# Reordered hand-overs in an attention and expert kernel: first expert's rows, gate rows, value splits

### Which function is being tuned?

```python
A = softmax(Q2 @ K2.T * s) - alpha * softmax(A1)   # Q2, K2, V from x; A1 is the same for all tokens
x = x + A @ V
xprev = concat([shift_state, x[:, :-1]])
xk = x + (xprev - x) * time_maa_k
xr = x + (xprev - x) * time_maa_r
slot = expert * C + position                        # C = 256 tokens for each expert
expert_in = zeros.at[slot].set(xk).reshape(16, 256, 512)
h = square(relu(expert_in @ w_key))
y = (h @ w_value)[slot]
out = x + sigmoid(xr @ w_recept.T) * y
```

### What was edited?

Four moves of work, and two of smaller size. (1) The load of the first expert's rows stands ahead of the last base store, and reads pieces of 512 bytes; key weights of the first expert are read in the order of rows that fits. (2) In each tile but a batch's first and last, the gate row's transposition stands ahead of the next row's three steps, and its split ahead of P^T's split, on ScalarE and VectorE. (3) In a batch's first tile each value split stands ahead of a move of P. (4) The splits of the gate weights stand behind those of z; the token count stands one step earlier.

```diff
--- before.py
+++ after.py
@@ -53,6 +53,8 @@
     out_v = A["out"].rearrange("b (p j) d -> b p (j d)", p=P)
     out_rows = A["out"].rearrange("b s d -> (b s) d")
     wkey_v = A["w_key"].rearrange("e (c p) f -> e p c f", p=P)
+
+    wkey_first = A["w_key"][0].rearrange("(p c) f -> p c f", p=P)
     wval_v = A["w_value"].rearrange("e (k p) d -> e p k d", p=P)
 
     with ExitStack() as ctx:
@@ -436,7 +438,10 @@
             load_residual(1)
 
             def load_unit(e, u):
-                if u < KU:
+                if u < KU and isinstance(e, int) and e == 0:
+                    src = wkey_first[:, :, u * CAP:(u + 1) * CAP]
+                    dst = w_raw[:, u, :].rearrange("p (c f) -> p c f", c=DC)
+                elif u < KU:
                     src = wkey_v[bass.ds(e, 1), :, :, u * CAP:(u + 1) * CAP].rearrange("a p c f -> (a p) c f")
                     dst = w_raw[:, u, :].rearrange("p (c f) -> p c f", c=DC)
                 else:
@@ -450,6 +455,12 @@
                 rows = xk_dram[bass.ds(e * CAP, CAP), :].rearrange("(k s) (c a i) -> a k (s c) i", k=32, a=4, i=32)
                 for a in range(4):
                     sp.dma_start(xrow[32 * a:32 * a + 32, :].rearrange("k (b i) -> k b i", i=32), rows[a]
+                                 ).then_inc(ld_xrow, 16)
+
+            def load_first_rows():
+                rows = xk_dram[0:CAP, :].rearrange("(k s) (a m) -> a k s m", k=32, a=4)
+                for a in range(4):
+                    sp.dma_start(xrow[32 * a:32 * a + 32, :].rearrange("k (s m) -> k s m", m=P), rows[a]
                                  ).then_inc(ld_xrow, 16)
 
             def load_gates(e):
@@ -484,12 +495,12 @@
 
             for u in range(1, UNITS):
                 load_unit(0, u)
+            for q in scattered:
+                sp.wait_ge(q, 16 * NT // 2)
+            load_first_rows()
             wait_x1(sp, B - 1, LATE - 1)
             wait_x1(sp, B - 1, J - 1)
             store_base(B - 1)
-            for q in scattered:
-                sp.wait_ge(q, 16 * NT // 2)
-            load_rows(0)
             sp.wait_ge(r_blocks, 1)
             load_rows(1)
             for k, q in enumerate(g_stored):
@@ -600,7 +611,6 @@
                     act.wait_ge(p_blocks, s + 1)
                     if i == 0:
                         for j in range(J):
-                            p_move(i, j)
                             act.wait_ge(out_done, OUT(b, DC + j) + 1)
                             if j == 0:
                                 if b:
@@ -608,20 +618,23 @@
                                 else:
                                     act.wait_ge(crow_stored, 16)
                             hi(v_hi[:, j, :], out_bank(OUT0 + DC + j), out_hi)
+                            p_move(i, j)
                     else:
                         for m in range(act_moves(i)):
                             p_move(i, m)
+                        if s + 1 >= LAG and i < J - 1:
+                            gate_split(s + 1 - LAG)
                         act.wait_ge(out_done, PV(b, i - 1) + 1)
                     act.wait_ge(p_act, s + 1)
                     act.wait_ge(p_dve, s + 1)
                     for g in range(2):
                         p_hi_part(g)
+                    if i == JH - 1:
+                        z_split(b, 15)
                     if b == 0 and i in WR_AT:
                         wr_split(2 * WR_AT.index(i))
                         wr_split(2 * WR_AT.index(i) + 1)
-                    if i == JH - 1:
-                        z_split(b, 15)
-                    if s + 1 >= LAG and i < J - 1:
+                    if s + 1 >= LAG and i == 0:
                         gate_split(s + 1 - LAG)
 
             for b in range(B):
@@ -768,7 +781,7 @@
 
 
             def slots_beside_first_z(c):
-                if c == 1:
+                if c == 0:
                     count_tokens()
                 elif c == 2:
                     link(nc.vector.memset(rank[:, :, 0, :], 0.0))
@@ -931,9 +944,9 @@
                     dve.wait_ge(p_blocks, s + 1)
                     if i == 0:
                         for j in range(J):
-                            p_move(8 + j)
                             dve.wait_ge(out_hi, HI(b, DC + j) + 1)
                             lo(v_lo[:, j, :], out_bank(OUT0 + DC + j), v_hi[:, j, :], out_free)
+                            p_move(8 + j)
                             if b == 0:
                                 slots_beside_value(j)
                             elif j in (1, 3, 5):
@@ -947,12 +960,16 @@
                         tt(b_row[:], row_ps, b_row[:], ALU.add).then_inc(row_ok, 1)
                     if s == NT - 1:
                         gate_split(L)
+                    if s + 1 >= LAG and i < J - 1:
+                        if i == 2:
+                            dve.wait_ge(row_ok, b + 1)
+                        gate_transpose(s + 1 - LAG)
                     if i and s + 2 >= LAG and s < NT - 2:
                         shifted_rows(s + 2 - LAG)
                     elif s == NT - 1:
                         row_step(L + 3, 0)
-                    if s + 1 >= LAG and i < J - 1:
-                        gate_transpose(s + 1 - LAG)
+                    if s + 1 >= LAG and 0 < i < J - 1:
+                        gate_split(s + 1 - LAG)
                     if i:
                         pv_evacuate(b, i - 1)
                     for g in range(2):
@@ -960,12 +977,12 @@
                     if s == NT - 1:
                         row_step(L + 3, 1)
                         row_step(L + 3, 2)
+                    if i == JH - 1:
+                        z_split(b, 15, 12)
                     if b == 0 and i in WR_AT:
                         wr_split(2 * WR_AT.index(i))
                         wr_split(2 * WR_AT.index(i) + 1)
-                    if i == JH - 1:
-                        z_split(b, 15, 12)
-                    if s + 1 >= LAG and i < J - 1:
+                    if s + 1 >= LAG and i == 0:
                         gate_split(s + 1 - LAG)
 
             for b in range(B):
@@ -977,9 +994,13 @@
 
             def row_blocks(e):
                 dve.wait_ge(ld_xrow, 64 * (e + 1))
-                if not (isinstance(e, int) and e == 0):
-                    dve.wait_ge(t_lo, e)
+                dve.wait_ge(t_lo, e)
                 nc.vector.transpose(row_t[:], xrow[:]).then_inc(r_blocks, 1)
+
+            def first_row_blocks():
+                dve.wait_ge(ld_xrow, 64)
+                nc.vector.transpose(row_t[:].rearrange("p (s c k) -> p s c k", c=DC, k=32),
+                                    xrow[:].rearrange("p (s i c) -> p s c i", c=DC, i=32)).then_inc(r_blocks, 1)
 
             def rows_split(e):
                 dve.wait_ge(t_hi, e + 1)
@@ -1023,7 +1044,7 @@
                 gate_split(n)
                 if n + 2 < NT:
                     shifted_rows(n + 2)
-            row_blocks(0)
+            first_row_blocks()
             rows_split(0)
             for u in range(1, KU):
                 unit_split(0, u)
```

### What did one profiled run look like?

The page is one execution under the profiler, slowest core; times in us unless marked ns, Lnnn a source line. Parts: engine busy times, 40 slices in busy tenths (PEclk is TensorE's granted clock), DMA queues, the critical chain, the costliest instruction groups (busy, mean ns, idle before and its releaser), DMA issues.

```text
span 1037.2 us, 15553 instructions
## 1 busy us (share of the span) xinstructions
PE 1020.9 (98%) x5276; PEld 870.5 (84%) x5276; DVE 720.7 (69%) x934; ACT 549.9 (53%) x964; POOL 520.9 (50%) x422
## 2 busy tenths in 40 slices
PE   8999999999999999999999999999999999999997
PEld 6778878888888888888888888799999999999995
DVE  5786485468575477576467576688888878888873
ACT  4336465346464355454355455376666566666563
POOL 0073355456356365356374478534555444455544
PEclk9999999999999999999999999999999999999999
DMA  7700022411142411143301153799999999999973
GB/s 248 262 20 1 21 74 100 162 41 64 54 170 103 171 34 54 56 177 109 132 28 46 61 166 121 232 287 248 241 271 260 241 263 274 238 261 267 247 223 40
DMA packets 160377, 157.27 MB, mean 152 GB/s; under 512 B 73784, under 2 KB 123448, under 8 KB 158280
## 3 DMA queue, kind: packets, MB, share of 16 engines
q1 hardware_dynamic: 149928, 129.33, 41.7%
q0 software_dynamic: 10400, 27.31, 10.6%
HBM read 115.42 MB, written 41.21 MB: 151 GB/s over the span
## 4 chain that ended last, share of the span: by engine, by line
PE 83%; DVE 4%; issue 1%; DMA 1%; ACT 1%; POOL 0%; SPq 0%; POOLq 0%; DVEq 0%; ACTq 0%
PE ps L1260 27%; PE ps L1262 27%; PE ps L1261 27%; PE ps L1301 1%; DVE xr_part L879 1%; DMA xk_slots<-xk,row_idx 0%; DVE pT_lo L707 0%; DMA xrow<-xk_slots 0%; DVE xr_part L876 0%; DVE ps L855 0%; DVE x L837 0%; PE ps L1391 0%; SPq L452 0%; DVE prob_t L929 0%; DVE neg_max L922 0%
## 5 line engine op out<-in xcount | busy, mean ns | idle before, releaser
L707 DVE TENSOR_TENSOR wu_lo<-w_raw,wu_hi 128x1024 fp32r<-128x1024 f32 x128 | 188.0, 1497 | 26.4 <-ACT wu_hi L522 25.8
L1221 POOL TENSOR_TENSOR h_lo<-hsq,h_hi 128x512 fp32r<-128x512 f32 x64 | 99.3, 1552 | 173.8 <-DVE hsq L1037 173.8
L558 ACT ACTIVATE ps<-prob_t 32x256 f32<-32x256 f32 x368 | 139.3, 379 | 24.0 <-DVE prob_t L929 19.7
L1260 PE MATMUL ps<-xe_hi,wu_hi 128*128 128x256 f32 x512 | 145.6, 284 | 2.4 <-DVE xe_lo L986 2.4
L1262 PE MATMUL ps<-xe_hi,wu_lo 128*128 128x256 f32 x512 | 145.6, 284 | 0.0
L1261 PE MATMUL ps<-xe_lo,wu_hi 128*128 128x256 f32 x512 | 145.6, 284 | 0.0
L522 ACT ACTIVATE wu_hi<-w_raw 128x1024 fp32r<-128x1024 f32 x128 | 129.7, 1047 | 0.0
L592 ACT ACTIVATE prob<-ps,neg_max 128x1024 f32<-128x1024 f32 x32 | 35.7, 1117 | 134.3 <-DVE neg_max L922 134.3
L662 ACT ACTIVATE relu<-ps 128x512 f32<-128x512 f32 x64 | 38.3, 599 | 124.0 <-PE ps L1262 124.0
L1260 PE MATMUL ps<-v_hi,pT_hi 128*128 128x512 f32 x256 | 101.7, 397 | 0.2
L1260 PEld LDWEIGHTS ps<-xe_hi,wu_hi 128*128 128x128 f32 x512 | 99.0, 193 | 3.4 <-issue 2.8
(11 more groups left out here) (189 smaller groups left out, 2368.6 us busy)
## 6 DMA issues: line engine op xcount, KB each, us to landing
w_raw<-in_L_cond_w_key SPq DMA_DIRECT2D x64, 512.0 KB, 7.4
w_raw<-in_L_cond_w_value SPq DMA_DIRECT2D x64, 512.0 KB, 5.7
g_row<-gate_slots SPq DMA_DIRECT2D x16, 514.0 KB, 5.3
x_in<-in_x SPq DMA_DIRECT2D x8, 1024.0 KB, 5.2
x<-in_x SPq DMA_DIRECT2D x4, 2048.0 KB, 9.0
out<-x SPq DMA_DIRECT2D x4, 2048.0 KB, 9.4
xrow<-xk_slots SPq DMA_DIRECT2D x64, 128.0 KB, 6.0
gate_rows<-xr SPq DMA_DIRECT2D x25, 256.0 KB, 2.0
```

The source lines that it names most:

```text
L558: op = nc.scalar.activation(out, in_, ACT.Copy)
L707: tt(out, in_, hi_part.bitcast(F32), ALU.subtract).then_inc(done, 1)
L1221: tt(h_lo[:, 2 * g:2 * g + 2, :].rearrange("p f n -> p (f n)"), hsq[:, g % 2, :], h_hi[:, 2 * g:2 * g + 2, :].rearrange("p f n -> p (f n)" ...
L1260: nc.tensor.matmul(out, l_hi, r_hi, start=start, stop=False)
```

### How long did it take before?

| | |
|---|---|
| time, median of 3 runs (range) | 1038.88 us (1037.11 to 1038.96) |
| profiled execution: its time / its span | 1038.96 us / 1037.2 us |
| TensorE busy | 1020.9 us (98%) |
| VectorE, ScalarE, GpSimd busy | 720.7, 549.9, 520.9 us |
| mean granted TensorE clock | 0.997 of full speed |
| DMA | 157.27 MB, mean 152 GB/s |

### Faster or slower?

New time over old: 0.9954, so close to no change.

The changed kernel takes 1033.69 us (median of 6 runs, 1033.05 to 1035.52) against 1038.84 us before (6 runs): a ratio of 0.9954 with a 95% interval of 0.9944 to 0.9965, or 5.15 us less. The two profiled executions stand 5.9 us apart (spans of 1037.2 and 1031.3 us), a little more than the medians.

What follows compares the result with a forecast made beforehand. TensorE, busy 98% of the span, was taken to bound the kernel, so only its waits or clock matter. Savings of 2.1 + 1.7 + 0.6 + 0.4 + 0.4 = 5.2 us gave 1034 us, range 1031.8 to 1037.2 us.

Steps and rivals of the forecast that it cites:

- wait at the hand-over to the experts: TensorE's largest wait, for the first expert's rows: store behind loads and 512-byte pieces save about 2.1 us.
- clock behind it: Granted clock of 0.59 for 4.2 us after the hand-over's wait: should hold with a short wait, saving 1.7 us.
- the gate row's split: Stage one: splitting the gate row ahead of P^T gives back about 0.6 of its 0.8 us wait.
- the value splits: Stage one, TensorE's 0.6 us of waits for value splits: putting values ahead of moves saves about 0.4 us.
- the token count: Stage one, TensorE's 0.8 us wait for token counts: counting one step earlier saves about 0.4 us.
- The wait and its floor: At the hand-over: ScalarE's gate copy, then xe_hi and xe_lo, set the first expert's start near 666.6 us.
- The rows were to land 4 to 5 us earlier: First expert's rows: with the store behind the loads and 512-byte pieces they land some 4 to 5 us earlier.
- The scores and gate product of the next tile hide it: Stage one: P^T's low part comes some 0.7 us later, but the next tile's TensorE work covers that.
- the feared cost on the later splits of x: Stage one: later splits of x partly pay for the about 0.4 us saved by counting tokens earlier.
- The way to a slower end: Second expert: late store pushes its rows, TensorE waits some 6 us for h_lo, about 1041 us; slower 0.06.

### Why was the prediction right, and where a term was wrong?

The forecast was 1034 us, by five terms: 2.1 us less wait at the hand-over to the experts, 1.7 us of clock behind it, 0.6 us from the gate row's split, 0.4 us from the value splits, 0.4 us from the token count. The median came out at 1033.69 us, 5.15 us below before. The two large terms, at the hand-over, held. The three small ones, of stage one, did not: they came to 1.06 us together in place of 1.4, and 0.88 us came from a move that had no term. That the sum fits so well is luck.

*Main cause: the order of the last base store and the first expert's rows.* Before, the 2 MB store was issued ahead of the last scatter, which took 5.09 us; TensorE then waited 2.41 us for the first expert's low part and ran at a mean granted clock of 0.59 in the 4.2 us behind that wait. With the store behind the loads, the loads were released 2.7 us after the scatter's issue, the wait was 0.30 us and the clock 1.00. The rows' part alone (store behind the loads, and larger pieces), put on the kernel before, took 1035.68 us (3.0 us less); the change without it took 1036.82 us, with the wait at 2.19 us and the clock at 0.61. Moving the store alone, with the old small pieces, cut the wait to 0.18 us, kept the clock, and gained 3.45 us from the first z matmul to the last matmul, against 5.58 us by the whole change; the larger pieces alone left 1.83 us of wait and 0.59 of clock. In the three traces with the store ahead of the loads, the last scatter released them 5.1 to 5.2 us after its issue; in the five with the store behind, 2.7 us after. The Trainium skill ("DMA: Bandwidth & Descriptors", section "Issuing engines are not separate DMA queues") says that DMAs issued from SyncE and from GpSimd run on the same 16 DMA engines and interleave. The traces agree: a store from SyncE slowed GpSimd's scatter from about 2.7 to 5.1 us.

*The wait and its floor: right, but narrowly.* It was said that ScalarE's gate copy would then set the floor and leave about 0.3 us of wait. The chain of the changed kernel goes through that copy at 661.67 us, and the wait is 0.30 us: 2.12 us gained. The rows were to land 4 to 5 us earlier, which was too much: counted from the first z matmul, VectorE began on them 2.2 us earlier with the rows' part alone, and 4.9 us earlier in the changed kernel, of which 1.94 us are the lead of stage one. That VectorE takes 2.03 us for the new transposition in place of 1.25 us was not counted either. In the changed kernel the transposition ended at 662.17 us and the copy at 662.27 us; with the rows' part alone the transposition ended 0.5 us behind the copy, and the wait was 0.84 us.

*The clock: right, a little too large.* From the first expert's first matmul to the last matmul of all the kernel took 360.98 us before and 359.46 us after, 1.52 us in place of 1.7. Before, after 2.41 us without a matmul, the granted clock stood at 0.50 from 669.7 to 672.7 us, the lower of its two levels (1.2 of 2.4 GHz). Matmuls followed each other at 0.21 us there and at 0.12 us at the higher level, less than a factor of two, so the mean of 0.59 overstates the loss. The clock followed the wait in all eight traces: with waits of 1.83, 2.19 and 2.41 us it was 0.59 to 0.61 right behind, with 0.18, 0.30 and 0.84 us it was 1.00.

*The step that failed: the gate row's split ahead of P^T's would give back about 0.6 us.* It gave nothing. With that part undone the changed kernel took 1033.18 us against 1033.69 us with it. TensorE's start at the first gate product came 0.88 us sooner than before, and 11 us later, at the tile behind it, 0.94 us were lost in a wait for P^T's low part. VectorE and ScalarE need about as long as TensorE for a tile, with their loop of maximum, exponential, transposition, moves and splits: near 150 us VectorE began one tile's maximum 11.5 us after the last one's in the changed kernel, and 11.3 us with the gate row's part undone, while TensorE's scores and product with V of a tile take 10.9 us. So VectorE came to P^T's low part of the last tile no sooner with the gate row's part (162.59 us) than without it (162.39 us), though TensorE did. "The scores and gate product of the next tile hide it", as the forecast put it, does not hold where the wait meets the last tile of a batch, which has no scores of the next tile ahead of its product with V. The second loss is one of phase. Near 640 us VectorE's multiplication of the gate row, on the way to the next gate product, took 1.65 us in the changed kernel; its line and those of the two GpSimd operations beside it, from the timelines of the two engines, changed kernel first (start us, us, engine, line, operation):

```profile
637.39 1.65 DVE L892 TENSOR_TENSOR xr_part<-xr_part,mr_row 128x512 f32<-128x512 f32 x1
...
637.21 1.29 POOL L1201 TENSOR_TENSOR late<-x,mk_row 128x512 f32<-128x512 f32 x1
638.45 1.74 POOL L1127 TENSOR_TENSOR dx<-x 128x512 f32<-128x512 f32 x1
```

and of the kernel before:

```profile
639.95 0.93 DVE L879 TENSOR_TENSOR xr_part<-xr_part,mr_row 128x512 f32<-128x512 f32 x1
...
639.04 1.29 POOL L1180 TENSOR_TENSOR late<-x,mk_row 128x512 f32<-128x512 f32 x1
640.30 1.74 POOL L1106 TENSOR_TENSOR dx<-x 128x512 f32<-128x512 f32 x1
```

Before, VectorE's multiplication starts late in one GpSimd operation and takes 0.93 us; after, it starts near the beginning of the same operation and takes 1.65 us. With no GpSimd operation beside it the same instruction took 0.69 us, near 160 us. TensorE's wait for this gate row grew to 0.77 us; with the gate row's part undone, the multiplication took 1.10 us and the wait was 0.23 us. So it is in all eight traces: 1.65 us and a wait of 0.77 us in the three with the gate row's part, 0.93 to 1.14 us and at most 0.26 us of wait in the five without it. The Trainium skill ("SBUF — State Buffer", section "Who interferes with whom") says that a VectorE instruction with two SBUF inputs contends with a GpSimd instruction that reads SBUF. Both operations here are of that kind, and the durations of 0.69 us alone and 0.93 to 1.65 us side by side agree.

*The value splits: too large,* 0.22 us in place of 0.4. *The token count: too small,* 1.10 us in place of 0.4: the wait of 0.84 us went wholly, and the feared cost on the later splits of x did not come. *A term that was left out: the gate weights' splits behind z's.* Before, VectorE split two tiles of gate weights in 1.28 us ahead of z's low part, and TensorE waited 0.58 us; after, z's low part comes first and the wait is gone: 0.88 us of lead. These two surpluses, 0.7 and 0.9 us, covered the gate row's part, which by the lead over its tiles even cost 0.26 us (0.16 us against the kernel with it undone), and the 0.2 us each that the values and the clock fell short. These three moves were not undone one by one. Their sizes are steps of TensorE's lead, which stand in the same places in all four traces of kernels with the moves, and in none of those without.

*The way to a slower end:* the second expert's rows, pushed by the late store, would keep TensorE waiting. In the changed kernel no such wait shows: its one wait for the low part of a hidden tile, of 0.60 us, comes near the end, at 1017.49 us, and the kernel before has the same one. With the small pieces under the new order it began to, at 0.45 us.

### What carries over to other kernels?

Where one core waits for a scatter, look for a bulk store issued ahead of it that nobody needs soon: order counts for more here than the size of the pieces. Price a wait on TensorE with the clock behind it, read from the granted clock of the next stretch; here it added 1.5 us to 2.4 us. And where, as here, the loop through two engines is as long as TensorE's tile, a reordering in the loop may only pick which wait is paid: follow the lead over the following tiles before it is counted.

### What did the runs show of the hardware that was not expected?

Removing a wait gave back more than the profile lists for it: 1.10 us for a wait of 0.84 us, and 0.88 us for one of 0.59 us. The listed wait counts from the end of the matmul before, 0.39 us behind its start, where the next would have followed after 0.23 us; and the first matmul behind such a wait takes 0.50 us where its like takes 0.39 us. The two make 0.16 + 0.11 = 0.27 us, about the whole difference.

The first 12 us vary by up to 2.4 us between executions. TensorE's timeline of the kernel with the rows' part alone:

```profile
6.55 1.11 PE L1291 MATMUL ps<-ident,wq_raw 128*128 128x128 f32 x4 [0.55 <-DMA wq_raw<-in_L_cond_Wq]
...
9.38 0.63 PE L1277 MATMUL ps<-wkT_hi,wqT_lo 128*128 128x512 f32 x1
9.81 0.63 PE L1275 MATMUL ps<-wkT_hi,wqT_hi 128*128 128x512 f32 x1
```

and of the kernel before, which did the same work there:

```profile
8.32 0.39 PE L1262 MATMUL ps<-wkT_hi,wqT_lo 128*128 128x512 f32 x1
8.55 0.40 PE L1260 MATMUL ps<-wkT_hi,wqT_hi 128*128 128x512 f32 x1
```

After a wait of 0.55 us for the first weights, matmuls followed each other at 0.43 us until 11.1 us; in the kernel before, with a wait of 0.22 us there, they followed at 0.23 us from about 8 us on. The column of the granted clock reads 1.00 in both, so the intervals are what tells here. By the first z matmul that execution was 1.97 us behind. That this start also makes the spread of the timed runs is likely, but was not shown.

An interval that stays open: from the first z matmul to the last matmul, the rows' part alone gained 2.92 us and the change without it 2.16 us, which makes 5.08 us, and the whole change gained 5.58 us. The rest is the hand-over's wait, 0.84 us with the rows' part alone and 0.30 us in the changed kernel: VectorE began on the rows 9.7 us behind the last scatter's issue with the rows' part alone, and 9.1 us behind it in the changed kernel. Why the rows landed later in the one was not settled.
